# Batch attention with the values stationary in four column tiles and the output made with channels on partitions

**Profile.** One profiled execution on the slowest core, in us unless ns is written; L12 is line 12 of the kernel. 1 busy time (PEld: TensorE's weight loads), 2 busy tenths in 40 slices (PEclk: granted clock), 3 DMA queues, 4 the chain that ended last, 5 costly groups with the idle time before them and its releaser, 6 DMA issues. The chain is left out here.

```text
span 2441.9 us, 88761 instructions
## 1 busy us (share of the span) xinstructions
PE 2228.5 (91%) x31908; PEld 1648.2 (67%) x31909; DVE 1559.4 (64%) x4582; ACT 1318.6 (54%) x3760; POOL 1078.5 (44%) x1053
## 2 busy tenths in 40 slices
PE   7989999989999899988999999999969999989994
PEld 4657777766888767766666666666645656666892
DVE  4577777766777543346777777777756776664442
ACT  3555555556777533335666666666645555542331
POOL 1023333325777300005666655666626666634115
PEclk9999999998999599998999999999989999989997
DMA  6630000000000000000101111100140000000112
GB/s 160 175 106 1 0 0 0 0 1 1 0 0 0 1 1 0 0 23 25 34 22 32 32 32 32 32 32 25 49 161 2 0 0 0 0 1 33 42 43 74
DMA packets 41213, 71.60 MB, mean 29 GB/s; under 512 B 6177, under 2 KB 30625, under 8 KB 40481
## 3 DMA queue, kind: packets, MB, share of 16 engines
q1 hardware_dynamic: 37792, 63.55, 8.7%
q0 software_dynamic: 3328, 6.82, 0.8%
HBM read 60.91 MB, written 9.44 MB: 29 GB/s over the span
## 5 line engine op out<-in xcount | busy, mean ns | idle before, releaser
L2363 DVE CUSTOM_DVE_ANT_0 xat_scores<-bank,xat_mask_b 128x257 f32<-128x257 f32 x512 | 207.0, 423 | 129.9 <-PE bank L2055 129.1
L2215 ACT ACTIVATE xat_scores<-xat_scores,xat_least 128x257 f32<-128x257 f32 x512 | 259.0, 506 | 30.0 <-DVE xat_least L2363 12.8
L1011 POOL TENSOR_TENSOR gqa_rnorm<-gqa_norm_min,gqa_minus_half 128x12 f32<-128x12 f32 x64 | 145.8, 2278 | 105.8 <-DVE gqa_norm_min L1088 105.8
L2117 PE MATMUL bank<-ident,xat_scores 128*128 128x128 f32 x1024 | 189.1, 287 | 0.0
L2229 ACT ACTIVATE xat_p_T<-bank 128x256 f32<-128x256 f32 x256 | 96.2, 376 | 158.8 <-PE bank L2117 158.8
L2266 POOL TENSOR_TENSOR xat_o<-xat_o_mixed,xat_rsum_of_row 128x128 f32<-128x128 f32 x128 | 58.5, 457 | 274.9 <-DVE xat_o_mixed L2383 274.9
L656 POOL TENSOR_TENSOR lin_q_softmax<-lin_q_exp,lin_q_rsum 128x512 f32<-128x512 f32 x64 | 66.7, 1042 | 246.3 <-DVE lin_q_rsum L712 246.3
L2117 PEld LDWEIGHTS bank<-ident,xat_scores 128*128 128x128 f32 x1024 | 116.1, 141 | 81.0 <-issue 48.2
L1359 POOL TENSOR_TENSOR bat_scores<-bat_scores,bat_max 128x512 f32<-128x512 f32 x128 | 131.7, 1039 | 56.0 <-DVE bat_max L1391 54.2
L1629 DVE SCALAR_TENSOR_TENSOR X<-bank,expert_shares,X 128x128 f32 (+1 forms) x256 | 71.8, 344 | 131.2 <-PE bank L1543 131.1
L1566 ACT ACTIVATE moe_gelu<-bank 128x512 f32<-128x512 f32 x128 | 76.4, 597 | 146.0 <-PE bank L1533 146.0
(11 more groups left out here) (308 smaller groups left out, 6187.9 us busy)
## 6 DMA issues: line engine op xcount, KB each, us to landing
glu_ctx_N<-in_ctxN SPq DMA_DIRECT2D x32, 576.0 KB, 4.3
xat_ctx_T<-in_ctxT SPq DMA_DIRECT2D x32, 516.0 KB, 3.4
xat_pad<-in_xat_pad SPq DMA_DIRECT2D x32, 128.5 KB, 3.2
expert_w<-in_glx_w SPq DMA_DIRECT2D x1, 4096.0 KB, 14.4
slot_rows<-gqa_zero_rows SPq DMA_DIRECT2D x1, 2560.0 KB, 10.9
slt_rows<-slot_rows SPq DMA_DIRECT2D x40, 64.0 KB, 1.8
slot_results<-slt_y POOLq DMA_DIRECT2D x40, 64.0 KB, 1.8
moe_w<-in_moe_w SPq DMA_DIRECT2D x2, 1024.0 KB, 5.9
```

What stands on the lines that cost most here:

```text
L1011: pool.tensor_tensor(rn[h][:, :], sm[h][:, :], half_neg[:, :], ALU.pow).then_inc(rnorm, 1)
L2117: m = pe.transpose(dst[:, c * P:(c + 1) * P], sx[j % 2][g][:, c * P:(c + 1) * P], k.ident[:, :])
L2215: act.activation(sx[j % 2][g][:, 0:J], sx[j % 2][g][:, 0:J], ACT.Exp, bias=mn[j % 2][g][:, 0:1], scale=-1.0, accum_out=sm[j % 2][:, g:g + ...
L2363: dve.tensor_tensor_reduce(sx[j % 2][g][:, 0:J], pS[g][:, 0:J], mb[slot][:, j, :], 1.0, BIG, ALU.add, ALU.min, mn[j % 2][g][:, 0:1]).then_ ...
```

**Old kernel.**

| what | before |
|---|---|
| time, median of 3 | 2437.85 us (2435.9 to 2439.02) |
| profiled execution, its time and its span | 2443.66 us, 2441.9 us |
| TensorE busy, whole span | 2228.5 us (91%) |
| VectorE, ScalarE, GpSimd busy, whole span | 1559.4, 1318.6, 1078.5 us |
| one step of the stage (690.76 to 697.94 us) | 7.18 us |
| busy in that step: TensorE, VectorE, ScalarE, GpSimd | 7.18, 5.68, 5.71, 5.45 us |
| granted TensorE clock in that step | 1.00 |
| TensorE's first projection and last output transpose of the stage | 564.85 us, 807.40 us |

**Task.**

```python
S, B, H = hidden_states.shape            # 128, 32, 128; NH 16, NKV 4, HD 8
q, k, v = ...                            # from ln1 @ qkv_weight.T
scores = jnp.einsum('bgqsd,bgtd->bgqst', qb, kb) * scale
scores = jnp.where(causal, scores, jnp.finfo(scores.dtype).min)
attn = jax.nn.softmax(scores, axis=-1)
ao = jnp.einsum('bgqst,bgtd->bgqsd', attn, vb)
ao = jnp.transpose(ao.reshape(B, NH, S, HD), (2, 0, 1, 3)).reshape(S, B, H)
proj = jnp.einsum('sbh,oh->sbo', ao, proj_weight)
```

**Patch.** The values of a group now lie in the middle of a row of zeros, 24 to each side, and a slice of 32 of these columns is the stationary operand, with head i's eight channels at column 8i. The turned probabilities are the moving operand. The four heads of a group add up in one PSUM region of 32 partitions, and the four groups stand in four such regions, so that the output has channels on partitions. A second pass with ones in place of the values gives the sums, spread over the same partitions. The transpose of the output and its copy go; VectorE writes the rows that the next stage reads. The probabilities have two buffers, and a step's products stand in one block, which waits for all four copies.

```diff
-    V1 = HD + 1
+    W, AT0 = 32, 24
+    VB = 2 * AT0 + HD
...
-        va = [sb(f"v_ones{i}", [P, G, V1]) for i in range(2)]
+        va = [sb(f"v_between_zeros{i}", [P, G, VB]) for i in range(2)]
+        ones = sb("ones_between_zeros", [P, VB])
...
-        pt = [sb(f"p_T{g}", [P, QH * P]) for g in range(G)]
-        rs = sb("rsum", [P, G * QH])
-        ao = sb("o", [P, G * QH, HD])
+        pt = [[sb(f"p_T{i}_{g}", [P, QH * P]) for g in range(G)] for i in range(2)]
+        rs = [sb(f"rsum{i}", [P, P]) for i in range(2)]
...
+        OC, RC = slice(0, P), slice(P, 2 * P)
...
-            def pv(s, slot, g):
-                pe.wait_ge(t_copied, G * s + g + 1)
+            def pv(s, slot):
+                pe.wait_ge(t_copied, G * s + G)
                 pe.wait_ge(v_copied, s + 1)
-                if g == 0:
-                    wait(pe, o_normed, s)
-                for i in range(QH):
-                    o = (g * QH + i) * V1
-                    m = pe.matmul(pO[:, o:o + V1], pt[g][:, i * P:(i + 1) * P], va[slot][:, g, :],
-                                  start=True, stop=True)
+                wait(pe, o_normed, s)
+                for out, of in ((OC, lambda g, at: va[slot][:, g, at]), (RC, lambda g, at: ones[:, at])):
+                    for i in range(QH):
+                        at = slice(AT0 - HD * i, AT0 - HD * i + W)
+                        for g in range(G):
+                            m = pe.matmul(pO[W * g:W * g + W, out], of(g, at), pt[slot][g][:, i * P:(i + 1) * P],
+                                          start=(i == 0), stop=(i == QH - 1))
                 m.then_inc(pv_made, 1)
-            def o_transpose(s, fronts):
...
                 scores(s, slot)
                 if first:
                     warm_up(pe, k, pO, 6)
                 else:
-                    pv(s - 1, 1 - slot, 0)
-                    if third(s):
-                        o_transpose(s - 2, s + 1)
                     p_transpose(s - 1, 2)
-                    pv(s - 1, 1 - slot, 1)
+                    p_transpose(s - 1, 3)
                 if not last:
                     front(s + 1, 1 - slot)
-                if not first:
-                    p_transpose(s - 1, 3)
-                    pv(s - 1, 1 - slot, 2)
                 p_transpose(s, 0)
                 if not first:
-                    pv(s - 1, 1 - slot, 3)
+                    pv(s - 1, 1 - slot)
                 p_transpose(s, 1)
...
-            def o_copy(s):
-                wait_apart(act, ot_made, s + 1)
-                act.activation(ALLA[:, :, s], pF[:, MC], ACT.Copy).then_inc(ot_copied, 1)
...
-            def o_norm(s):
-                dve.wait_ge(pv_made, G * s + G)
-                o3 = pO[:, 0:G * QH * V1].rearrange("p (g d) -> p g d", d=V1)
-                dve.reciprocal(rs[:, :], o3[:, :, HD]).then_inc(recip, 1)
+            def o_norm(s, slot):
+                dve.wait_ge(pv_made, s + 1)
+                dve.reciprocal(rs[slot][:, :], pO[:, RC]).then_inc(recip, 1)
                 dve.wait_ge(recip, s + 1)
-                wait(dve, ot_made, s)
-                dve.tensor_tensor(ao[:, :, :], o3[:, :, 0:HD], spread(rs[:, :], HD), ALU.mult).then_inc(o_normed, 1)
+                dve.tensor_tensor(ALLA[:, :, s], pO[:, OC], rs[slot][:, :], ALU.mult).then_inc(o_normed, 1)
```

More of the change, by code:

```diff
@@ L1175, in stage_batch_attention @@
         kb = [sb(f"k_blocks{i}", [P, QH, P]) for i in range(2)]
-        va = [sb(f"v_ones{i}", [P, G, V1]) for i in range(2)]
+        va = [sb(f"v_between_zeros{i}", [P, G, VB]) for i in range(2)]
+        ones = sb("ones_between_zeros", [P, VB])
         sx = [sb(f"scores{g}", [P, QH, P]) for g in range(G)]
         mx = [sb(f"max{g}", [P, QH]) for g in range(G)]
-        pt = [sb(f"p_T{g}", [P, QH * P]) for g in range(G)]
-        rs = sb("rsum", [P, G * QH])
-        ao = sb("o", [P, G * QH, HD])
+        pt = [[sb(f"p_T{i}_{g}", [P, QH * P]) for g in range(G)] for i in range(2)]
+        rs = [sb(f"rsum{i}", [P, P]) for i in range(2)]
         pS, pT, pO, pF = k.bank[0:4], k.bank[4:6], k.bank[6], k.bank[7]
-        QKC, VC, MC = slice(0, 2 * P), slice(2 * P, 2 * P + G * HD), slice(3 * P, 4 * P)
+        QKC, VC = slice(0, 2 * P), slice(2 * P, 2 * P + G * HD)
+        OC, RC = slice(0, P), slice(P, 2 * P)
         ALLT = k.LT[:, :, :].rearrange("p t (b s) -> p (t b) s", s=S)
@@ L1192, in stage_batch_attention @@
         t_made, t_copied, pv_made = sem("p_transposed"), sem("pT_copied"), sem("pv_made")
-        recip, o_normed, ot_made, ot_copied = sem("recip_done"), sem("o_normed"), sem("o_transposed"), sem("oT_copied")
+        recip, o_normed = sem("recip_done"), sem("o_normed")
         ctx.callback(leave_stale, k, sems, scope)
         block = ctx.enter_context(nc.Block())
-        def third(s):
-            return not isinstance(s, int) or s >= 2
         @block.sync
@@ L1209, in front @@
                 wait(pe, v_copied, s)
-                wait(pe, ot_copied, s - 2)
                 pe.matmul(pF[:, 0:P], w_q[:, :], ls[slot][:, :], start=True, stop=True)
@@ L1229, in p_transpose @@
                 m.then_inc(t_made, 1)
-            def pv(s, slot, g):
-                pe.wait_ge(t_copied, G * s + g + 1)
+            def pv(s, slot):
+                pe.wait_ge(t_copied, G * s + G)
                 pe.wait_ge(v_copied, s + 1)
-                if g == 0:
-                    wait(pe, o_normed, s)
-                for i in range(QH):
-                    o = (g * QH + i) * V1
-                    m = pe.matmul(pO[:, o:o + V1], pt[g][:, i * P:(i + 1) * P], va[slot][:, g, :],
-                                  start=True, stop=True)
-                m.then_inc(pv_made, 1)
-            def o_transpose(s, fronts):
[L1243 to L1246, removed]
+                wait(pe, o_normed, s)
[5 more added lines that the diff above has]
+                                          start=(i == 0), stop=(i == QH - 1))
+                m.then_inc(pv_made, 1)
             def body(s, slot, first, last):
@@ L1250, in body @@
                     warm_up(pe, k, pO, 4)
-                    pe.wait_ge(ones_set, 2)
+                    pe.wait_ge(ones_set, 4)
                     front(s, slot)
@@ L1256, in body @@
                 else:
-                    pv(s - 1, 1 - slot, 0)
-                    if third(s):
-                        o_transpose(s - 2, s + 1)
                     p_transpose(s - 1, 2)
-                    pv(s - 1, 1 - slot, 1)
+                    p_transpose(s - 1, 3)
                 if not last:
                     front(s + 1, 1 - slot)
-                if not first:
-                    p_transpose(s - 1, 3)
-                    pv(s - 1, 1 - slot, 2)
                 p_transpose(s, 0)
                 if not first:
-                    pv(s - 1, 1 - slot, 3)
+                    pv(s - 1, 1 - slot)
                 p_transpose(s, 1)
                 if last:
-                    pv(s, slot, 0)
-                    o_transpose(s - 1, s + 1)
                     p_transpose(s, 2)
-                    pv(s, slot, 1)
                     p_transpose(s, 3)
-                    pv(s, slot, 2)
-                    pv(s, slot, 3)
-                    o_transpose(s, s + 1)
+                    pv(s, slot)
             steps(pe, S, body)
@@ L1291, in v_copy @@
             def v_copy(s, slot):
-                wait(act, pv_made, G * (s - 1))
-                act.activation(va[slot][:, :, 0:HD], pF[:, VC].rearrange("p (g d) -> p g d", d=HD),
+                wait(act, pv_made, s - 1)
+                act.activation(va[slot][:, :, AT0:AT0 + HD], pF[:, VC].rearrange("p (g d) -> p g d", d=HD),
                                ACT.Copy).then_inc(v_copied, 1)
@@ L1298, in exp, with t_copy @@
                 act.activation(sx[g][:, :, :], sx[g][:, :, :], ACT.Exp).then_inc(s_exp, 1)
[L1300 to L1304, removed]
-            def o_copy(s):
-                wait_apart(act, ot_made, s + 1)
-                act.activation(ALLA[:, :, s], pF[:, MC], ACT.Copy).then_inc(ot_copied, 1)
+            def t_copy(s, slot, g):
+                act.wait_ge(t_made, G * s + g + 1)
+                wait(act, pv_made, s - 1)
+                act.activation(pt[slot][g][:, :], pT[g % 2][:, :], ACT.Copy).then_inc(t_copied, 1)
             def keep_row(t):
@@ L1315, in body @@
                 if first:
-                    act.wait_ge(ones_set, 2)
+                    act.wait_ge(ones_set, 4)
                     front(s, slot)
@@ L1319, in body @@
                 else:
-                    t_copy(s - 1, 1)
+                    t_copy(s - 1, 1 - slot, 1)
                     v_copy(s, slot)
@@ L1323, in body @@
                     exp(s - 1, 3)
-                    if third(s):
-                        o_copy(s - 2)
-                    t_copy(s - 1, 2)
+                    t_copy(s - 1, 1 - slot, 2)
                 exp(s, 0)
@@ L1330, in body @@
                 if not first:
-                    t_copy(s - 1, 3)
```

(16 more changed lines are left out.)

**Predicted.** The prediction took the batch attention's loop from scores through group 3's copy, products and transposes to the next scores as the bound. 31 steps x 0.87 us = 27 us more, start and tail about even, gave 2465 us, range 2449 to 2477.

**Effect.** The kernel needs nearly the same time, 0.42% more.

| what | before | after |
|---|---|---|
| time, median of 11 | 2441.3 us (2435.9 to 2446.52) | 2450.37 us (2446.25 to 2457.57) |
| ratio after to before | | 1.0042 (95% interval 1.003 to 1.0054) |
| profiled execution: time, span | 2443.66, 2441.9 us | 2444.76, 2442.4 us |
| one step of the batch attention in its loop | 7.18 us | 7.72 us |

What follows compares the result with a forecast made beforehand.

Steps and rivals of the forecast that it cites:

- The direction: Whole kernel: slower was given 87%, faster 8%, within 0.2% 5%.
- the loop that sets the step: Batch attention: scores, mask, maximum, subtraction, exponential, ScalarE's group 3 copy, last products, last transposes, next scores; 0.7 to 1.1 us longer.
- The products may start up to 0.3 us earlier: Batch attention step: no older product stands before group 3's products, so they may begin up to 0.3 us sooner.
- the 0.87 that was forecast: Growth of one batch attention step in us, taken 31 times to give 27 us.
- The forecast's terms: Batch attention step: 0.9 to 1.3 us more products, up to 0.3 us earlier start, given as 0.7 to 1.1 us.
- start and tail: Batch attention outside its 31 repeated steps: claimed about even, adding nothing to the 27 us.
- TensorE's saved work: Batch attention: TensorE's 2 us saved per step would not count, as TensorE would wait before group 3's copy.
- The block's length: All new products behind group 3's copy: 64 records take 1.7 to 2.1 us in place of 0.81 us.
- The reciprocal: VectorE in batch attention: 16 to 128 columns, about 0.95 us, adding 0.1 us at most to the step.
- The way to a faster kernel: Loop no limit, TensorE's saving counts, VectorE next bound at about 6.4 us a step: about 2413 us, chance 8%.

**Why the prediction had the right cause and more than twice the size.**

The prediction was slower by 27 us, 2465 us; measured were 10.3 us more (7.3 to 13.2), with a median of 2450.37 us. The direction and the loop that sets the step after the change were right. The size was not, since this loop did not set the step before.

- **The main cause.** The changed kernel makes all products of a step in one block, behind ScalarE's copy of the last group's probabilities and ahead of the last transposes and the next step's scores. This stretch is part of a loop that sets the step after the change: from the scores over mask, maximum, subtraction, exponential, that copy, the products and the transposes to the next scores. A step grew from 7.18 to 7.72 us, and the batch attention from 241.7 to 256.5 us. When ScalarE's copy was moved ahead of the next exponential and the block ahead of the transposes that wait for this exponential, with no work changed, a step took 6.60 us and the kernel 2417.37 us, 0.94% less than before. When half of the block was left out, a step lost 0.86 us for 0.88 us of block.
- **The step that failed: the loop was taken for the limit before the change, too, and "The products may start up to 0.3 us earlier".** The products start 0.56 us earlier. The kernel before had slack in the loop. The last group's copy ended at 696.08 us and its products began at 696.57, 0.49 us later, since TensorE was still busy with products and transposes of other groups; it had no gap in 190 us of the stage (600 to 790 us). So its own unbroken list set the step of 7.18 us, and the loop alone, by this reading, could have closed some 0.5 us sooner. That is read from the trace; no run took work from TensorE in the old order. After the change the products begin 0.05 us behind the copy, and the copy itself starts 0.11 us earlier in the step; before, its transposes had ended only 0.04 us ahead of it. The block is 1.08 us longer, so a step grew by 1.08 - 0.56 + 0.02 = 0.54 us in place of the 0.87 that was forecast. (The forecast's terms, 0.9 to 1.3 us less up to 0.3, span 0.6 to 1.3 and not the 0.7 to 1.1 that it gave; 0.54 lies below either.) Over 31 steps that is 16.7 us in place of 27; the stage showed 14.8, its start and tail giving some 2 us back.
- **TensorE's saved work.** The prediction held that it would not count, since TensorE would wait instead. In the step after it has 6.02 us of work in 7.72, 1.16 us less than before, and waits 1.29 us for one exponential. The prediction had put the saving at 2 us.
- **The block's length was right.** The prediction gave 1.7 to 2.1 us by the first stage's products in four column tiles; measured are 1.89 us in place of 0.81, which is 1.08 us more. The Trainium skill says in "TensorE: Matmul & The Clock Gate", Part 3, that products in distinct column groups run at the same time. The trace agrees: 64 records of 273 ns took 1.89 us, 30 ns each, while four transposes of 287 ns on the whole array took 0.58 us, 145 ns each.
- **What lies outside the stage was left out.** Of the 14.8 us the whole kernel shows 10.3 (7.3 to 13.2). A later stage, which the change does not touch, took 7.0 us less in its trace: a pause of 4.5 us on TensorE is missing, with the slower clock behind it. The pause goes with TensorE's program: it came again when only VectorE's work in the kernel before was changed, and went when some products were added to TensorE's list long before. Removing it in that way made the kernel only 2.0 us faster (interval 4.1 faster to 0.2 slower), where 4 to 7 were expected, while another stage's trace was 2.8 us longer. So the pause is shown, and its share of the 4.5 us that are missing stays open.
- **The reciprocal.** The prediction sized it at 0.95 us and called it nearly free; it takes 0.96 us. With it made short again the changed kernel kept its step of 7.72 us (2452.68 us), and with it made long in the kernel before that kept 7.18 us (ratio 1.0002, 0.9989 to 1.0014). The Trainium skill says in "VectorE: DVE Perf Modes", "First, the fixed hardware budget", that a reciprocal is an iterative division. The price is from the traces: from 16 to 128 columns it grew by 701 ns, 6.3 ns a column; no run here shows how the division is made.
- **The way to a faster kernel.** The prediction named it: the loop no longer the limit and VectorE next, 2413 us. The changed kernel does not take it, but with the copy and the block moved forward it does, with 2417.37 us.

**What to carry to other kernels.**

Where steps overlap, look first for an engine without a gap over many steps: its list is likely the limit, and a loop through the other engines may have slack. Find that slack, for a change that lengthens the loop costs what it adds less the slack: here 1.10 us less 0.56. Once the loop is the limit, work taken out elsewhere turns into waiting. When a form that is cheaper needs all its inputs at once, look for the place in the lists where the engine waits anyway, and bring forward the copy that it needs: here the same work in another order was worth 1.1 us a step. Work out the new start of the moved piece from the end of what releases it, not from where the old piece happened to start.

**What was not expected of the hardware.**

TensorE stopped for 4.5 us in the middle of a run of 64 equal records with nothing in the profile that released it. Transfers took most of the time of the DMA engines then (share 0.97 in 1815 to 1818 us, 0.69 from 1816.6 to 1821.0), but the same products ran without a pause after the change at a share of 0.94 (1822.23 to 1823.42 us). Two traces with the same TensorE program have the pause at the same four records, and the five with other programs show no wait of this kind above 1.3 us near there. The Trainium skill says in "Runtime: NRT & Kernel Launch", "Instruction fetch mechanics", that each engine's sequencer fetches its program in blocks of 256 instructions through a DMA queue of its own, and that this is mostly hidden. The traces fit a fetch that was not hidden. In that of before, the queue "q8 instruction" moved one packet of 16384 bytes from 1818.59 to 1819.58 us, inside the pause, and TensorE went on 1.44 us later, at 1821.02. In the clamped attention up to 1860 us the seven traces have eight such waits of 0.9 us or more, and each ends 1.3 to 1.5 us after a packet of that queue. In the two long pauses the packet began only 2.1 and 2.2 us after TensorE had stopped, and no run here shows why.
